# A graph network in one program: operands of VectorE left in PSUM in the edge passes, and a second operation in the attention passes' comparisons

## The edit

In the sorts the two wide comparisons per row become two small ones per tile, in a layout without strides. The filters' biases are added by PE, as a matmul of ones with the biases cut into three bf16 parts (made once by a new phase, `split_biases`, not shown), and sigmoid and product read PSUM. The filters are spread evenly: 52 units of 8 tiles each in L0's pass and in all three attention passes. Attention scales its rows by weights that stay in PSUM, and its comparisons get a multiplication by 1.0. In L3 the weight times vector is added after the rows are turned, from PSUM, in place of ScalarE's copy; the edge weights come as one DRAM row that is broadcast to all partitions. L2's filters are loaded in two DMAs per row.

```diff
 sort_edges
-                    nc.vector.tensor_copy(short[h][:, :], meta[h][:, :]).then_inc(s["shortened"], 1)
-                    dve.wait_ge(s["shortened"], q + 1 + UP)
-                    for part, n_hot in ((0, P), (1, NB)):
-                        nc.vector.tensor_tensor(hot[h][:, part * P:part * P + n_hot, :], wide_iota[:, 0:n_hot, :],
-                                                over_blocks(short[h][:, part * TPR:(part + 1) * TPR], n_hot), ALU.is_equal)
...
+                        for t in range(QUAD * c, QUAD * c + QUAD):
+                            for half, n_hot in ((0, P), (1, NB)):
+                                nc.vector.tensor_scalar(hot[h][:, t, half, 0:n_hot], iota[:, 0:n_hot],
+                                                        meta[h][:, half * TPR + t:half * TPR + t + 1], None, ALU.is_equal)
 GatedFilters
+        self.nc.tensor.matmul(self.ps_gf[:, :, :, :], self.ones[:, :], self.b[:, :], start=True, stop=False, skip_group_check=True)
...
-            last = self.nc.tensor.matmul(self.ps_gf[:, 2 * j:2 * j + 2, :], self.attr_t[i][:, t * P:(t + 1) * P],
-                                         self.w[:, :, :], start=True, stop=True, skip_group_check=True)
+            last = self.nc.tensor.matmul(self.ps_gf[:, j, :, :], self.attr_t[i][:, t * P:(t + 1) * P],
+                                         self.w[:, :, :], start=False, stop=True, skip_group_check=True)
...
-        nc.vector.tensor_tensor(self.before_gate[i][:, half, :, :], by_tile[:, :, 0, :], over_blocks(self.b[:, 0, :], 2),
-                                ALU.add).then_inc(self.biased, 1)
-        nc.vector.tensor_tensor(self.filt[i][:, half, :, :], by_tile[:, :, 1, :], over_blocks(self.b[:, 1, :], 2),
-                                ALU.add).then_inc(self.filtered, 1)
...
-            nc.vector.tensor_tensor(self.out[h][:, 4 * i:4 * i + 4, :].rearrange("p (a j) f -> p a j f", a=2),
-                                    self.filt[i][:, :, :, :], self.gate[i][:, :, :, :], ALU.mult).then_inc(self.made, 1)
+        self.nc.scalar.activation(self.gate[half][:, :, :], self.ps_gf[:, :, 0, :], ACT.Sigmoid).then_inc(self.sigmoid, 1)
...
+        self.nc.vector.tensor_tensor(self.out[h][:, t:t + 2, :], self.ps_gf[:, :, 1, :], self.gate[half][:, :, :],
+                                     ALU.mult).then_inc(self.made, 1)
 attend
-                nc.vector.tensor_tensor(by_head, by_head, rows[j][:, t, F:F + H].rearrange("p t (h o) -> p t h o", o=1)
-                                        .to_broadcast([P, QUARTER, H, F // H]), ALU.mult).then_inc(s["rows_scaled"], 1)
+                weights = ps_x[:, P:P + R].rearrange("p (h t o) -> p t h o", h=H, o=1)[:, t, :, :]
+                nc.vector.tensor_tensor(by_head, by_head, weights.to_broadcast([P, QUARTER, H, F // H]),
+                                        ALU.mult).then_inc(s["rows_scaled"], 1)
...
-                                                   index[j][:, a, 2 * TPR + t:2 * TPR + t + 1], None, ALU.is_equal)
+                                                   index[j][:, a, 2 * TPR + t:2 * TPR + t + 1], 1.0, ALU.is_equal, ALU.mult)
...
                 pe.wait_ge(s["columns_filled"], n + UP)
+                pe.wait_ge(s["rows_scaled"], it * 16 + 4 * j + UP)
 largest_messages
-                            nc.scalar.copy(rows_t[i][:, :], ps_m[i][:, :]).then_inc(copied[i], 1)
...
-                        ins = nc.vector.scalar_tensor_tensor(rows[h][:, t, :], wide[:, :], meta[h][:, TPR + t:TPR + t + 1],
-                                                             rows[h][:, t, :], ALU.mult, ALU.add)
...
+                        nc.vector.scalar_tensor_tensor(rows_t[i][:, :], factor[h][:, c * 4 * P:(c + 1) * 4 * P], w_column[:, :],
+                                                       ps_m[i][:, :], ALU.mult, ALU.add).then_inc(copied[i], 1)
 gnn_kernel
-                   for first, turns in ((0, ROWS // 2), (ROWS // 2, ROWS // 4), (ROWS // 4 * 3, ROWS // 4))] + [None]
+        filters = [(ordered["src"], gated_kept, i * CHUNKS, L2_gnn_W_gate, L2_gnn_W_filt, bias_parts) for i in range(4)]
```

More of the change, by code:

```diff
@@ L271, in sort_edges @@
     moved = [sb(f"moved{h}", [P, TPR, width], F32) for h in range(2)]
-    hot = [sb(f"hot{h}", [P, P + NB, TPR], BF16) for h in range(2)]
-    short = [sb(f"short{h}", [P, 2 * TPR], BF16) for h in range(2)]
+    hot = [sb(f"hot{h}", [P, TPR, 2, P], BF16) for h in range(2)]
     low_t = [sb(f"low_t{i}", [P, QUAD * P], F32) for i in range(2)]
@@ L691, in _ @@
                         sp.wait_ge(multiplied[h], it * 2 + UP)
-                        sp.dma_start(factor[h][:, :, :], factors[it * 2 + h]).then_inc(factor_loaded[h], 16)
+                        for a in range(2):
+                            sp.dma_start(factor[h][:, a * (TPR // 2):(a + 1) * (TPR // 2), :], factors[it * 4 + (2 * h + a)]
+                                         ).then_inc(factor_loaded[h], 16)
+                    if extra and h == 0:
+                        extra.sp(sp, it, 0)
         @block.gpsimd
@@ L710, in _ @@
                 with act.Fori(0, ROWS // 2) as it:
[L711 to L716, removed]
+                    for i in range(2):
+                        extra.copy(act, it, i)
+                        for half in range(2):
+                            extra.gates(act, it, i, half)
+                    extra.store(act, it, 0)
+                extra.finish(act, ROWS // 2)
         @block.vector
@@ L733, in add_group @@
                     between(pair)
[L734 to L737, removed]
+                    if extra and pair in (2, 5):
+                        extra.combine(dve, it, 0, it, h, pair // 5)
             sums.groups(dve, add_group)
@@ L742, in _ @@
             if extra:
-                pe.wait_ge(extra.params_loaded, 64 + UP)
+                extra.start_pe(pe)
             with pe.Fori(0, ROWS // 2) as it:
@@ L746, in _ @@
                     if extra:
-                        extra.turn(pe, it, h, 0)
+                        extra.turn(pe, it, 0, it, h)
                     pe.wait_ge(sums.hots[h], it + 1 + UP)
@@ L752, in _ @@
                             pe.wait_ge(multiplied[h], it * 2 + (1 + 2 * pair // PAIRS) + UP)
[L753 to L756, removed]
+                        if extra and pair in (1, 4):
+                            extra.multiply(pe, it, h, pair // 4)
                         sums.sum_pair(pe, it, h, pair, lambda t: rows[h][:, t, :])
@@ L1322, in _, with split_biases @@
                         sig.raise_(last, product)
-class GatedFilters:
[L1329 to L1334, removed]
+def split_biases(nc, sb, psum, sem, k, b_gate, b_filt, parts):
+    whole, rest, back = (sb(n, [1, 2 * D], F32) for n in ("whole", "rest", "back"))
+    part = sb("part", [1, 3, 2, 2 * D], BF16)
+    loaded, steps, stored = sem("split_loaded"), sem("split_steps"), sem("split_stored")
+    with k.block() as block:
+        @block.sync
+        def _(sp):
+            for i, b in enumerate((b_gate, b_filt)):
+                sp.dma_start(whole[:, i * D:(i + 1) * D], b.rearrange("(o f) -> o f", o=1)).then_inc(loaded, 16)
+            sp.wait_ge(steps, 9 + UP)
+            sp.dma_start(parts, part[:, :, :, :]).then_inc(stored, 16)
+            sp.wait_ge(stored, 16 + UP)
+        @block.vector
+        def _(dve):
+            c = Chain(dve, steps)
+            dve.wait_ge(loaded, 32 + UP)
+            c.step(nc.vector.tensor_copy(rest[:, :], whole[:, :]))
+            for i in range(3):
+                c.step(nc.vector.tensor_copy(part[:, i, 0, :], rest[:, :]))
+                nc.vector.tensor_copy(back[:, :], part[:, i, 0, :])
+                c.step(nc.vector.tensor_copy(part[:, i, 1, :], part[:, i, 0, :]))
+                if i < 2:
+                    c.step(nc.vector.tensor_tensor(rest[:, :], rest[:, :], back[:, :], ALU.subtract))
@@ L1335, in __init__ @@
+class GatedFilters:
+    UNIT = TPR // 2
+    def __init__(self, nc, sb, psum, sem, k, buffers, attr, kept, first, w_gate, w_filt, b_parts):
+        self.nc, self.ident, self.first, self.held, self.buffers = nc, k.ident[:, :], first, k.held, buffers
+        self.all_ones = k.ones[0:3, :]
+        self.attr_dram = attr.rearrange("(u t p) f -> u p t f", t=self.UNIT, p=P)
         self.kept_dram = kept
-        self.params = (w_gate, b_gate, w_filt, b_filt)
-        self.attr = [sb(f"attr{h}", [P, self.HALF, D], F32) for h in range(2)]
@@ L1342, in __init__ @@
         self.w = sb("w_gated", [P, 2, D], F32)
-        self.b = sb("b_gated", [P, 2, D], F32)
+        self.b = sb("b_gated", [3, 4 * D], BF16)
+        self.ones = sb("ones_gated", [3, P], BF16)
         self.ps_t = psum("ps_attr", [P, 4 * D], F32)
[L1345 to L1349, removed]
@@ L1351, in load_params @@
-    def load_params(self, sp):
[L1352 to L1358, removed]
+        self.ps_gf = psum("ps_gate_filt", [P, 2, 2, D], F32)
@@ new lines, in __init__ @@
```

(82 more changed lines are left out.)

138 lines of the change are left out of this document (66 added, 72 removed).

## The computation

```python
# L0: weighted sum over edges
out = segment_sum((h @ W)[dst] * edge_weight[:, None], src) + bias
# L1: three attention layers (3, 3 and 1 heads), each
e = leaky_relu(alpha_src[src] + alpha_dst[dst], 0.2)
e = exp(e - segment_max(e, dst)[dst])
out = segment_sum((e / (segment_sum(e, dst)[dst] + EPS))[:, :, None] * hid[src], dst)
# L2: gated filters of the edge features, times the neighbour, mean by src
messages = sigmoid(edge_attr @ W_gate + b_gate) * (edge_attr @ W_filt + b_filt) * node_hidden[dst]
# L3: largest message by dst
msgs = z[dst] @ Wd + z[src] @ Ws + edge_weight[:, None] * ww[None, :] + bm
agg = segment_max(msgs, dst)
```

## Where the time went without the edit

| | us |
|---|---|
| time, median of 3 runs (22160.96 to 22176.02) | 22164.11 |
| the profiled execution's own time | 22195.93 |
| its span in the profile | 22194.2 |
| busy in the span: PE / DVE / ACT / POOL | 10818.2 / 11506.0 / 2466.6 / 14505.8 |
| sort by src, stretch 553 to 2790: length / DVE busy / POOL busy | 2237 / 1561 / 1672 |
| pass of L0, stretch 5700 to 8350: length / PE / DVE / POOL busy | 2650 / 1577 / 1278 / 1661 |
| second attention pass, 11500 to 13850: length / PE / DVE / POOL busy | 2350 / 1155 / 1310 / 1735 |
| third attention pass, 14250 to 16530: length / PE / DVE / POOL busy | 2280 / 897 / 1057 / 1685 |
| pass of L3, 19600 to 21890: length / PE / DVE / POOL busy | 2290 / 908 / 971 / 1738 |

### Profiler output for the unedited kernel

The page is one execution under the profiler, slowest core; times in us unless marked ns, Lnnn a source line. Parts: engine busy times, 40 slices in busy tenths (PEclk is TensorE's granted clock), DMA queues, the critical chain, the costliest instruction groups (busy, mean ns, idle before and its releaser), DMA issues. The chain is left out here.

```text
span 22194.2 us, 223298 instructions
## 1 busy us (share of the span) xinstructions
PE 10818.2 (49%) x46701; PEld 8249.6 (37%) x46701; DVE 11506.0 (52%) x38536; ACT 2466.6 (11%) x5484; POOL 14505.8 (65%) x14342
## 2 busy tenths in 40 slices
PE   6666676664466652554424454233333333334344
PEld 4444464443455542343313333122233333222223
DVE  5777677775454543555545555344444444434443
ACT  0000000000211111111101111000011000012221
POOL 0777717775466656777667776677754777457775
PEclk9999999999777775777757777566665666655655
DMA  1333320001233332222222222211122333333333
GB/s 41 101 103 105 101 20 4 4 4 29 80 91 90 91 91 75 70 72 72 69 63 69 72 72 69 47 42 41 41 55 90 102 101 101 105 98 96 97 97 113
DMA packets 1967397, 1600.58 MB, mean 72 GB/s; under 512 B 784983, under 2 KB 1715827, under 8 KB 1950843
## 3 DMA queue, kind: packets, MB, share of 16 engines
q0 software_dynamic: 454464, 740.12, 13.3%
q1 hardware_dynamic: 1054960, 635.67, 10.3%
q10 hardware_dynamic: 457608, 221.53, 3.5%
HBM read 1122.25 MB, written 486.96 MB: 73 GB/s over the span
## 5 line engine op out<-in xcount | busy, mean ns | idle before, releaser
L1599 POOL DMA_INDIRECT p_rows<-gat_table,p_meta x4992 | 5247.5, 1051 | 1665.4 <-issue 1521.2
L703 POOL DMA_INDIRECT p_rows<-table_l,p_meta x3328 | 3274.0, 984 | 1792.8 <-issue 1030.9
L1823 PE MATMUL p_ps_sum<-p_hot,p_rows 128*102 128x256 f32 (+3 forms) x9984 | 2409.2, 393 | 256.3 <-DVE p_hot L1694 255.6
L1715 DVE TENSOR_TENSOR acc<-p_ps_sum,acc 102x256 f32 (+1 forms) x2496 | 1042.8, 418 | 2846.7 <-PE p_ps_sum L1823 2719.5
L660 PE MATMUL p_ps_sum<-p_hot,p_rows 128*128 128x256 f32 (+1 forms) x6656 | 1653.4, 409 | 1615.6 <-DVE p_rows L730 1411.0
L445 POOL DMA_INDIRECT ordered_dst<-p_moved,p_place x1664 | 1655.7, 995 | 946.4 <-issue 525.7
L660 PEld LDWEIGHTS p_ps_sum<-p_hot,p_rows 128*128 128x128 f32 x6656 | 1448.8, 250 | 1877.3 <-issue 1430.4
L1823 PEld LDWEIGHTS p_ps_sum<-p_hot,p_rows 128*102 128x102 f32 (+1 forms) x9984 | 1817.4, 205 | 771.8 <-DVE acc L1715 257.2
L1910 POOL DMA_INDIRECT p_rows<-table_l,p_meta x1664 | 1738.4, 1045 | 541.7 <-issue 531.8
L445 POOL DMA_INDIRECT ordered_src<-p_moved,p_place x1664 | 1670.6, 1004 | 551.8 <-issue 511.8
L420 PE MATMUL p_ps_read<-p_table,p_low_t 128*128 128x98 f32 x6656 | 1731.2, 416 | 0.0
(11 more groups left out here) (310 smaller groups left out, 17876.3 us busy)
## 6 DMA issues: line engine op xcount, KB each, us to landing
p_attr<-ordered_src SPq DMA_DIRECT2D x208, 512.0 KB, 4.2
gated_kept<-p_gated ACTq DMA_DIRECT2D x208, 512.0 KB, 2.8
p_factor<-gated_kept SPq DMA_DIRECT2D x104, 1024.0 KB
best_rows<-p_back ACTq DMA_DIRECT2D x104, 1024.0 KB
p_moved<-in_edge_attr SPq DMA_DIRECT2D x207, 512.0 KB, 5.1
p_rows<-table_l,p_meta POOLq DMA_INDIRECT x4992
p_rows<-gat_table,p_meta POOLq DMA_INDIRECT x4992
sums<-p_out SPq DMA_DIRECT2D x130, 256.0 KB, 2.4
```

What stands on the lines that cost most here:

```text
L703: pool.indirect_dma_start(out=rows[h][:, t, :], out_offset=None, in_=table, in_offset=bass.IndirectOffsetOnAxis(ap=index[:, t:t + 1], axis ...
L1599: pool.indirect_dma_start(out=rows[j][:, t, :], out_offset=None, in_=table, in_offset=bass.IndirectOffsetOnAxis(ap=of[:, a, u:u + 1], axis ...
L1715: nc.vector.tensor_tensor(to, ps_sum[pair % SLOTS][0:W, :], to, ALU.add).then_inc(s["added"], 1)
L1823: last = nc.tensor.matmul(ps_sum[pair % SLOTS][0:W, 0:P + q * P], rows[j][:, a * TPR + 2 * pair + q, :], hot[a][:, pair, q * P:P + q * WIN ...
```

## Forecast, written ahead of the run

POOL's issue of indirect DMAs was taken to bound most passes. Gains of 255 (attention), 140 (last pass), 80 (sorts) and 280 us (first pass), less about 20, gave 735 us less: 21,430 us, range 21,200 to 21,800.

## On the chip

The kernel now needs 3.5% less time.

The changed kernel takes 21382.35 us (median; 21380.03 to 21388.85) against 22162.53 us of the kernel before in the same comparison: a ratio of 0.9647, 95% interval 0.9631 to 0.9664, 780 us less. The profiled execution's span went from 22194.2 to 21387.1 us.

A forecast was written before the change was run, and what follows sets the result against it.

The forecast's parts named there:

- POOL is the limit, and only shorter DMAs or a shorter wait shorten a pass: Six of eight edge passes: POOL issues without pause, 1664 indirect DMAs each, so only shorter DMAs help; the first waits on PE.
- DMAs are long where DVE has many operations with both tensor operands in SBUF: Edge passes: DVE contends with POOL, giving DMA means of 1051 ns in attention, 1045 last pass, 1004 sort, 971 first pass.
- 140 were forecast for the operand's place: Last pass: with one operand of the mixing in PSUM, the DMA mean falls from 1045 to about 960 ns, 140 us.
- Attention: 255 us: Attention passes: with one operand of the scaling in PSUM, the mean of 4992 DMAs falls from 1051 to about 1000 ns.
- Comparisons do not trouble POOL, and the multiplication by 1.0 is worth nothing: Attention's comparisons: the multiplication is priced at nothing, as DVE is not the limit there and comparisons seem not to trouble POOL.
- Sorts: 80 us: Both sorts: without the wide comparisons, the mean of 3328 DMAs falls from 1004 to 980 ns; called the doubtful term.
- The doubt about DVE: Sorts: 32 small comparisons at an estimated 0.16 us need 2.8 us more per row, within DVE's idle 6.5 us.
- The rival's 520 us: Sorts: small comparisons cost 287 ns each, DVE binds both by 520 us, DMAs do not shorten; time 22,420 us; slower 0.06.
- First pass: 280 us, because half of its gating moves away: First pass: waits 299.6 us on PE; half its gating moves to the third attention pass, so about 280 us go.
- L2's pass gains nothing: Second graph pass: it keeps its product of two SBUF operands, so it gains nothing.
- The extra phase and loads: 20 us: Whole kernel: the added phase and loads cost about 20 us.

## Afterwards

### Why the prediction was right in its time, and where its steps missed

The forecast was 735 us less (21,430 us, range 21,200 to 21,800); 780 us went. The main cause of the measured gain is that POOL, which issues 1664 indirect DMAs in each sort and pass and paces them, is held up less. Its busy time, nearly all of it these DMAs, went from 14505.8 to 13960.2 us: fewer of them start inside VectorE instructions that read only SBUF, and none waits any more for the end of the last pass's run of 16. And in the first pass (L0's) POOL's wait on PE went from 299.6 to 2.7 us. That the sum came so near is in part luck: attention gave 62 us less than its term, the sorts 58 and the first pass 44 more.

- **POOL is the limit, and only shorter DMAs or a shorter wait shorten a pass.** Right. The idle gaps stayed (1520 us of issue in attention before and after), and the differences of POOL's rows sum to about 808 us where the spans of the two profiles differ by 807.
- **DMAs are long where DVE has many operations with both tensor operands in SBUF.** The contention was right, its measure was too simple. Such an instruction holds a DMA that starts inside it (here and below: 0.05 us or more after its start, 0.2 us or more before its end): in attention all 547 were lengthened before, and none of 182 once the weights stayed in PSUM. But the busy time of these operations does not give the cost; it depends on how many DMAs start inside one, and on whether they follow each other without a break. With the last pass's addition reading two SBUF operands again, as single instructions of 751 ns, only 14 DMAs started inside one and the mean stayed at 949 ns. With the old last pass put back and its 16 additions made four at a time, the mean was 953 ns and the kernel took 21,370.2 us, where the same additions in one go had given 1045 ns. In that unbroken run of 4.31 us a DMA waited for the last addition and took 2.58 us in place of 0.95, once in nearly every row. The change broke the run up, and that is the main reason for the last pass's 146 us; 140 were forecast for the operand's place, and that the two agree is luck.
- **Attention: 255 us.** 193 were measured, the term that was sized too high. The mean went to 1013 ns and not to 1000. The place of the operand gave about half of it: with the weights back in SBUF alone the DMAs rose to 1032 ns and the kernel took 21,491.5 us. What the term left out is that a DMA freed from the scaling meets the next instructions. In the traces, the time above the median of DMAs that end behind a scaling fell from 209 to 4 us, and behind the gating's product from 59 to 11; that of all attention's DMAs fell only from 524 to 346, so the rest, the comparisons above all, took some 75 us more.
- **Comparisons do not trouble POOL, and the multiplication by 1.0 is worth nothing.** The second half was right: without it the kernel took 21,401 us and the comparisons 294 ns for 292, both within what untouched code varies. The first half was wrong for attention: in the changed kernel all 184 DMAs that start inside the wider of its two comparisons are lengthened. With a column of ones as the factor the comparisons took 371 ns, the DMAs 999 ns, and the kernel 21,316 us.
- **Sorts: 80 us.** 138 were measured, the term that was sized too low; the sorts' DMAs lost all of their length above the usual one (mean 959, median 958 ns), not half. In the kernel before, 204 DMAs started inside one of the two wide comparisons, of 1.23 and 0.97 us, and took 129 us above the median; with the small ones in their place no DMA takes more than 1035 ns. That the wide comparisons were the cause rests on these traces; no run put them back alone. The doubt about DVE was not borne out: the small comparisons last 272 to 281 ns each, near attention's 287, but they overlap and occupy 178 ns each (1182.2 us in the page's group for 6656), near the estimated 0.16 us, and POOL's wait on DVE in the src sort is 26.8 us, where it was 23.2. The rival's 520 us do not follow from its own figures: 32 comparisons of 287 ns less the 2.2 us that go are 7.0 us per row, 0.5 more than DVE idled, which makes about 100 us in the 208 rows of both sorts.
- **First pass: 280 us, because half of its gating moves away.** The size was near (324), the reason was wrong. With half of all filters in the first pass again, in the new form, POOL waited 4.6 us on PE and the kernel took 21,411.6 us, within the uncertainty of the comparison. What went was a chain: PE had waited 575.4 us for ScalarE's copy, which stood in its queue behind a sigmoid, behind DVE's additions of the biases. With the biases added by PE and the sigmoid reading PSUM half by half, PE's wait for that copy is 5.8 us; which of the two counts more is not separated. The pass's DMAs, 37 us shorter, were not in the term: 71 of them had ended behind the old gating's product of two SBUF operands.
- **L2's pass gains nothing.** Right: 7 us, less than its DMAs vary between runs. Its product of two SBUF operands, two instructions of 1.2 us one after the other, is still there, all 61 DMAs that start inside one are lengthened, and the mean is 992 ns, where it was 997.
- **The extra phase and loads: 20 us.** Little of it shows: the first DMA of the src sort starts at 588.1 us where it started at 578.7, and the passes' differences alone make up that of the spans.

The Trainium skill, "SBUF — State Buffer", section "Who interferes with whom", says that VectorE and GpSimd share one pair of SBUF ports as an exclusive lock, and that a VectorE instruction with two SBUF inputs contends with a GpSimd instruction that reads SBUF. Attention's trace agrees: with the weights in SBUF all 539 DMAs that start inside a scaling are lengthened, with the weights in PSUM none of 182. The Trainium skill, "SBUF — State Buffer", section "SBUF: two separate sides", has the pair held by whichever starts first for its whole instruction and the other blocked. The sorts agree, where a DMA ends 0.83 us after the one wide comparison that it met. The run of 16 additions differs: there 103 DMAs waited past the ends of several instructions for the last one, and the measurement decides.

Open: why comparisons of the same form cost attention so much and L2's pass about 8 us above the median. In attention, at 12000 us of the changed kernel, DVE's round of scaling, addition and two comparisons takes 1.65 us, as long as a held DMA of 1.35 us and its gap of 0.30, so that DMA after DMA meets the comparisons at the same point; that this makes the difference is not shown. Nor is it shown why a column of ones as the factor shortens the DMAs.

### What to carry to other kernels

Where GpSimd's indirect DMAs pace a loop, compare their mean with their median. If the mean is higher, look in order of time for the VectorE instruction behind whose end the long ones end. If it reads only SBUF, an operand in PSUM can free them (attention's 98 us); a long run of such instructions is worth breaking up, with scans, waits or reads of PSUM between (the last pass's 146 us). Then look again, as the freed DMAs may meet the next instruction. A wait that is put down to PE is followed one engine further: here it was the order in ScalarE's queue. Moving work to another stage is worth a run of its own, since the moved part may not have been what the stage waited for.

### What was not expected of the hardware

A longer instruction on VectorE made another engine's shorter: comparisons with a second operand from SBUF took 371 for 292 ns, and the indirect DMAs beside them 999 for 1013 ns, so that the kernel gained 66 us. And two DMAs went through a run of DVE's additions, and the third then took 2.58 us, until after the last of them.
